# Linear attention and a folded feed-forward layer: four more slots in the first pass, weights staged more sparsely

## What was changed

The second pass begins in slot 28 instead of 24, so four more key tiles (24 to 27) are worked in the first pass, and only 28 to 31 are left for the second, in its slots s = 6 to 9 as before. The fold's two products start in slots 12 and 20 instead of 8 and 16; the query steps of the first pass start in 12 instead of 11; the key-value pieces of the first sequence start in slot 22 instead of 19. Blocks of weight rows are staged and centred in two slots of three up to slot 11 and in each of slots 12 to 19. The value weight and the second auxiliary weight are loaded in slot 9 instead of at the start. The number of slots grows from 59 to 63. No computation is added or taken away.

```diff
--- before.py
+++ after.py
@@ -20,25 +20,32 @@
 EPS_LN = 1e-5
 EPS_ATTN = 1e-6
 ALPHA = 0.125
-B0 = 24
+B0 = 28
 SLOTS = B0 + NG + 3
-FIRST_Q = 8
-FIRST_P = 16
+FIRST_Q = 12
+FIRST_P = 20
+FIRST_KV = 22
 NSTAGE = 2 * NCH
+CENTRED_IN = (1, 2, 4, 5, 7, 8, 10, 11, 12, 13, 14, 15, 16, 17, 18, 19)
 
 
 def k_tile(T):
 
-    if 0 <= T < B0 + 4:
+    if 0 <= T < B0:
         return T
-    return T - 2 if B0 + 6 <= T < B0 + 10 else None
+    return T - 6 if B0 + 6 <= T < B0 + 10 else None
+
+
+def centred_at(T):
+
+    return CENTRED_IN.index(T) if T in CENTRED_IN else None
 
 
 def q_at(T):
 
     s = T - B0
-    if 11 <= T < 23:
-        return [T - 11]
+    if FIRST_Q <= T < FIRST_Q + 12:
+        return [T - FIRST_Q]
     if s in (4, 5):
         return [2 * s + 4, 2 * s + 5]
     return [s + 8] if 8 <= s < 24 else []
@@ -64,7 +71,8 @@
 
     s = T - B0
     if T < B0:
-        return 0, [2 * (T - 19), None, 2 * (T - 19) + 1] if 19 <= T < 23 else [None] * 3
+        n = 2 * (T - FIRST_KV)
+        return 0, [n, None, n + 1] if 0 <= n < NCH else [None] * 3
     return 1, {12: [None, 0, 1], 13: [2, None, 3], 14: [4, None, 5], 15: [6, 7, None]
                }.get(s, [None] * 3)
 
@@ -185,7 +193,7 @@
             return ps_t[g % 2]
         if g < B0:
             return ps_t[0]
-        return ps_th[1 if g in (B0, B0 + 6) else 0]
+        return ps_th[1 if g == NG - 2 else 0]
 
     def ps_turn2(g):
 
@@ -358,12 +366,13 @@
                 b = den_at(T - 1)
                 if b is not None:
                     keep(b)
-                if 3 <= T + 3 < NSTAGE:
-                    stage(T + 3)
-                if T == NSTAGE - 2:
+                n = centred_at(T)
+                if n is not None and n + 3 < NSTAGE:
+                    stage(n + 3)
+                if n == NSTAGE - 2:
                     load_bias()
-                if T in (NSTAGE, NSTAGE + 1):
-                    load_b(T - NSTAGE)
+                if T in (FIRST_P, FIRST_P + 1):
+                    load_b(T - FIRST_P)
                 if T == B0 - 1:
                     load_b(2)
                 if b is not None:
@@ -482,16 +491,17 @@
             e.memset(ones_b[:], 1.0).then_inc(g_const, 1)
             big("a1", big_a1, a1_d)
             load("wq", wq_b[:], wq_d)
-            load("wv", wv_b[:], wv_d)
-            big("a2", a2_b, a2_d)
             e.wait_ge(g_const, 2)
             norm1(0)
             for T in range(SLOTS):
                 s = T - B0
                 if T < B0 and k_tile(T + 1) is not None:
                     norm1(k_tile(T + 1))
-                if T < NSTAGE:
-                    centre(T)
+                if centred_at(T) is not None:
+                    centre(centred_at(T))
+                if T == 9:
+                    load("wv", wv_b[:], wv_d)
+                    big("a2", a2_b, a2_d)
                 if s - 3 == NG - 1:
                     mean4()
                 for g in b_tiles(T - 1)[1:]:
@@ -521,7 +531,7 @@
             k_free = [None]
 
             def t1(g):
-                s = g - B0 if g < B0 + 4 else g + 2 - B0
+                s = g + 6 - B0
                 e.wait_ge(g_xn, g + 1)
                 if g >= NT:
                     e.wait_ge(a_xt, g)
@@ -531,16 +541,11 @@
                     e.wait_ge(a_gt, 1)
                 elif g == 19:
                     e.wait_ge(a_kvt, 1)
-                elif 19 < g < B0:
-                    e.wait_ge(a_kv, 2 * (g - 19))
+                elif FIRST_KV < g < B0:
+                    e.wait_ge(a_kv, min(2 * (g - FIRST_KV), NCH))
                 elif g >= B0:
-                    if s < 3:
-                        e.wait_ge(v_p, 2 * NCH)
-                    else:
-                        e.wait_ge(a_t, s - 2)
-                    if s == 1:
-                        e.wait_ge(a_den, 2)
-                    elif g == B0 + 6:
+                    e.wait_ge(a_t, s - 2)
+                    if g == NG - 2:
                         e.wait_ge(v_t2, s - 1)
                 for c in range(NCH):
                     i = e.transpose(chunk(ps_turn(g), c), chunk(xn_b[g % 3], c), eye_b[:])
@@ -548,8 +553,8 @@
 
             def t2(g):
                 e.wait_ge(g_xn2, g + 1)
-                if g in (0, 7):
-                    e.wait_ge(a_xt, B0 + g if g else B0 + 1)
+                if g == 7:
+                    e.wait_ge(a_xt, NG - 1)
                 if g < 2:
                     e.wait_ge(v_p, 2 * NCH)
                 elif g < NT:
@@ -607,7 +612,7 @@
 
                 e.wait_ge(a_kvt, seq + 1)
                 if seq == 0:
-                    e.wait_ge(a_xt, NT + 4 + c // 2)
+                    e.wait_ge(a_xt, FIRST_KV + 1 + c // 2)
                     if c == 0:
                         e.wait_ge(g_w, NSTAGE)
                 n = seq * NCH + c
@@ -695,7 +700,7 @@
             def ffn_half(g, h, b, u):
                 if h == 0:
                     e.wait_ge(*turned2(g))
-                    if u is not None and u != B0 + 6:
+                    if u is not None and u != NG - 2:
                         e.wait_ge(a_xt, u + 1)
                     if b is not None and b < 6:
                         e.wait_ge(a_den, b + 1)
@@ -1100,8 +1105,8 @@
                     phi_q(q_at(T)[0])
                 if b_tile(T - 1) is not None and s - 1 >= NT and s - 1 != NG - 2:
                     xn2t(s - 1)
-                if T < NSTAGE:
-                    weight_sums(T)
+                if centred_at(T) is not None:
+                    weight_sums(centred_at(T))
                 if kvs[1] is not None:
                     kv_out(seq, kvs[1])
                 for g in b_tiles(T)[:1]:
```

## What the kernel has to compute

```python
def reference(x, Wq, Wk, Wv, Wo, weight, aux1, aux2, bias):
    # attention, 16 heads of 64; phi = elu + 1
    h = layernorm(x)
    q, k, v = heads(h) @ Wq, heads(h) @ Wk, heads(h) @ Wv
    kv, z = phi(k).T @ v, phi(k).sum(rows)         # over all 2048 rows
    ctx = (phi(q) @ kv) / (phi(q) @ z + 1e-6)
    x = x + layernorm(merge(ctx) @ Wo)
    # feed-forward
    h = layernorm(x) @ weight @ aux1 @ aux2
    return x + layernorm(tanh(h + bias))
```

## Baseline

| what | us |
|---|---|
| time, median of 3 runs | 496.86 (496.31 to 497.88) |
| profiled execution, span of its slowest core (core 7) | 493.5 |
| spans of the eight cores | 488.8 to 493.5 |
| TensorE / ScalarE busy | 408.4 (83%) / 349.7 (71%) |
| GpSimd / VectorE busy | 307.1 (62%) / 285.5 (58%) |
| VectorE waiting for x, first 75 us (10 times) | 25.0 |
| cast of the transposed tile, slots 9 and 10 (fold, no query step) | starts 69.20 and 74.25, step 5.05 |
| the same, slots 15 and 16 (fold and query step) | starts 105.41 and 111.48, step 6.07 |
| square of the attention output, two slots later on (query step, no key tile) | starts 313.13 and 321.78, step 8.65 |

### Profiler output for the unedited kernel

One profiled execution on the slowest core, in us unless ns is written; L12 is line 12 of the kernel. 1 busy time (PEld: TensorE's weight loads), 2 busy tenths in 40 slices (PEclk: granted clock), 3 DMA queues, 4 the chain that ended last, 5 costly groups with the idle time before them and its releaser, 6 DMA issues.

```text
span 493.5 us, 10228 instructions; the slowest of 8 cores (488.8 to 493.5 us)
## 1 busy us (share of the span) xinstructions
PE 408.4 (83%) x3008; PEld 207.2 (42%) x3008; DVE 285.5 (58%) x343; ACT 349.7 (71%) x494; POOL 307.1 (62%) x489
## 2 busy tenths in 40 slices
PE   0435498998889878995989989998999989989973
PEld 0334355554444443542444434443444444444430
DVE  2354567889689945556666684774544455252323
ACT  1576667996778554876568868886888886766663
POOL 4567665885143655567788684676576676667654
PEclk9999999999999998999899989999999999999986
DMA  7999996563252246335422622552652743653204
GB/s 175 270 243 264 251 262 206 173 172 129 71 149 87 87 133 170 129 115 141 159 105 90 172 88 98 153 180 88 159 186 88 183 159 139 153 194 120 86 0 170
DMA packets 29877, 73.98 MB, mean 150 GB/s; under 512 B 4480, under 2 KB 12800, under 8 KB 29824
## 3 DMA queue, kind: packets, MB, share of 16 engines
q1 hardware_dynamic: 22848, 51.85, 34.3%
q10 hardware_dynamic: 4608, 16.78, 10.0%
q0 software_dynamic: 2368, 4.72, 6.6%
HBM read 60.88 MB, written 16.91 MB: 158 GB/s over the span
## 4 chain that ended last, share of the span: by engine, by line
PE 33%; issue 21%; POOL 16%; DVE 10%; ACT 9%; DMA 8%; POOLq 1%; ACTq 1%; DVEq 0%; SPq 0%
PE PS_H L519 13%; PE PS_A L519 8%; POOL r_s L407 6%; DMA first<-x 5%; POOL ve_s L405 5%; PE PS_G L519 4%; PE PS_K L519 4%; DVE big_aq L864 4%; DMA xb_b<-wt 3%; POOL big_aq L478 2%; ACT exq_b L996 2%; POOL mb_s L473 2%; DVE kf_b L796 2%; ACT junk_b L1063 1%; PE PS_A L546 1%
## 5 line engine op out<-in xcount | busy, mean ns | idle before, releaser
L519 PE MATMUL PS_H<-big_wt,xn2t_b 128*128 128x512 bf16 x432 | 101.8, 384 | 1.1 <-DVE xn2t_b L804 0.7
L407 POOL TENSOR_TENSOR r_s<-ve_s,pw_s 128x1 f32<-128x1 f32 x128 | 80.9, 632 | 19.3 <-POOL ve_s L405 0.4
L405 POOL TENSOR_SCALAR ve_s<-ss_s 128x1 f32<-128x1 f32 x96 | 31.3, 326 | 66.1 <-ACT junk_b L1063 46.6
L1063 ACT ACTIVATE junk_b<-big_aq,nm_s 128x1024 bf16<-128x1024 f32 x32 | 36.7, 1147 | 44.7 <-DVE big_aq L864 44.4
L519 PE MATMUL PS_A<-big_a,qf_b 128*128 128x512 bf16 x256 | 62.4, 394 | 6.8 <-DVE big_aq L864 6.8
L864 DVE SCALAR_TENSOR_TENSOR big_aq<-PS_A,r_s,xb_b 128x1024 f32<-128x1024 f32 x24 | 30.8, 1283 | 53.9 <-POOL r_s L407 53.9
L519 PEld LDWEIGHTS PS_H<-big_wt,xn2t_b 128*128 128x128 bf16 x432 | 41.2, 99 | 48.4 <-issue 5.5
L796 DVE SCALAR_TENSOR_TENSOR kf_b<-ex_b,kf_b 128x1024 bf16<-128x1024 bf16 x32 | 46.2, 1443 | 12.7 <-ACT ex_b L986 12.2
L871 DVE SCALAR_TENSOR_TENSOR big_aq<-big_aq,r_s 128x1024 f32<-128x1024 f32 x31 | 39.6, 1277 | 20.0 <-POOL big_aq L449 20.0
L811 DVE SCALAR_TENSOR_TENSOR qf_b<-exq_b,qf_b 128x1024 bf16<-128x1024 bf16 x32 | 45.9, 1435 | 4.5 <-ACT exq_b L996 4.4
L405 POOL TENSOR_SCALAR ve_s<-ag_s 128x1 f32<-128x1 f32 x32 | 15.7, 491 | 52.7 <-DVE ag_s L789 52.0
(11 more groups left out here) (112 smaller groups left out, 783.7 us busy)
## 6 DMA issues: line engine op xcount, KB each, us to landing
first<-x ACTq DMA_DIRECT2D x32, 512.0 KB, 5.5
xb_b<-x SPq DMA_DIRECT2D x32, 512.0 KB, 3.4
y<-big_aq SPq DMA_DIRECT2D x31, 512.0 KB, 2.7
rdbc_b<-rden_scratch SPq DMA_DIRECT2D x16, 512.0 KB, 6.9
xb_b<-wt SPq DMA_DIRECT2D x8, 512.0 KB, 12.7
xb_b<-wo SPq DMA_DIRECT2D x8, 512.0 KB, 8.4
big_a<-a POOLq DMA_DIRECT2D x1, 2048.0 KB, 42.2
big_aq<-a POOLq DMA_DIRECT2D x1, 2048.0 KB, 74.3
```

The source lines that it names most:

```text
L405: small(e.tensor_scalar(ve, var, scale, float(EPS_LN), ALU.mult, ALU.add))
L407: return e.tensor_tensor(dst, ve, pw_s[:], ALU.pow)
L519: return e.matmul(out, lhsT, rhs, start=start, stop=stop, skip_group_check=True)
L1063: e.activation(junk(), x1_b[g % 5], AF.Square, bias=nm1_s[:, g:g + 1], accum_out=ss_s[j][:, 1:2]).then_inc(a_s3, 1)
```

## A guess before measuring

It took data to bound the early slots, and TensorE with the small-operation chain through GpSimd and ScalarE the second pass. +10.5 - 5 - 6 - 1 = -1.5 us gave about 495.4 us, range 488.5 to 502.

## On the chip

Change in run time: +3.0%.

The changed kernel took 512.68 us (509.31 to 514.51), the kernel before 496.59 us beside it; the ratio is 1.0297, with a 95% interval of 1.0267 to 1.0327. It is slower by 16.1 us.

A forecast was written before the change was run, and what follows sets the result against it.

The forecast's parts named there:

- +10.5 us for the early slots: First pass before the fold: twelve slots at about 4.85 us, 58.2 us instead of 47.7 us for eight.
- -5 us for the fold: Sixteen fold slots: 105.5 us instead of 110.4 us, with key-value extraction off query-step slots and lighter last four slots.
- -6 us for four second-pass slots: First four second-pass slots, without their key tiles: about 32 us instead of 38.05 us.
- -1 us for the next: Second-pass slot 4, which ended the fourth key tile: nearly 1 us less.
- The mechanism named: Early slots: a third of the weight rows and the second auxiliary weight removed, so data-paced slots shorten to about 4.85 us.
- its rival: Early slots stay at 5.4 us, costing 17 us, time about 502 us; slower by over 0.3% had chance 0.32.
- its two reasons: Early slots: first auxiliary weight still fills the queues up to slot 5; the second comes in at slot 9.
- priced at 5.05 us against 6.07 us: Last four fold slots: no query step, so 5.05 us each against 6.07 us.
- the prediction had let these stay: Second pass after slot 4: later slots and the tail keep their time.
- The prediction's 8 us for each slot: First four second-pass slots: each near 8.0 us without its key tile's transposes, products, norm and exponentials.

## Review

### Why the prediction was wrong

The prediction was 495.4 us, within 488.5 to 502; the kernel takes 512.7 us. Its sum was +10.5 us for the early slots, -5 us for the fold, -6 us for four second-pass slots and -1 us for the next, -1.5 us in all. The trace (mean of the cores, 15.8 us more) has +17.6, +0.9, -4.6 and +1.2 us (from the fifth slot on), and +0.7 us ahead of the first cast. The steps that failed are two prices above all: the length of an early slot, 5.4 us and not 4.85 us, and the shorter fold, which did not come.

**Main cause.** The second pass was delayed by more than it was shortened. Four key tiles were moved out of slots where they cost 0 to 2.6 us each into slots of their own, 4.3 us or more each. With the start of the second pass moved from slot 24 to 28 and nothing else changed, the kernel took 512.71 us against 495.81 us before, as much as with the whole change (512.68 us). In the changed kernel itself the second pass started 19.3 us later (mean of the cores), and its first four slots took 33.5 us instead of 38.1 us. TensorE's busy time did not move (409.5 against 408.4 us): the same work with 16 us more idle time around it.

**Twelve early slots at 4.85 us, +10.5 us.** They took 64.5 us, 5.4 us each, so the term was +17.6 us. The mechanism named (less data, shorter slots) holds only from slot 7 on, where five slots took 23.5 us, 4.7 us each (29.3 us with the weight rows and the second auxiliary weight loaded as before). Slots 0 to 6 took 40.9 us, as before (41.1 us). There the first auxiliary weight is still being loaded, for 41.5 us, and an x load beside it takes 11.2 us; the missing third of the weight rows and the missing second auxiliary weight, which had been queued behind the first, ease that by only 0.8 us. With only one eighth of the first auxiliary weight loaded, and used for all eight partial products, the x load took 5.5 us, the seven slots 34.0 us, and the kernel 502.08 us. The prediction had this as its rival (early slots at 5.4 us, +17 us) and had the size right, but set the resulting time at 502 us since the other terms were wrong as well. Of its two reasons the first held; the second weight, which comes in at slot 9, did not show there: slots 9 to 11 took 5.2, 4.4 and 5.2 us.

**Sixteen fold slots shorter by 5 us.** They grew by 0.9 us, 112.7 to 113.6 us up to the first square of the attention output. Two things that the term left out show in the trace. First, the entry: before, the cast of tile 24 stood inside the first attention product, 1.67 us ahead of the square; now the cast of tile 27 is 8.0 us ahead of it (186.72 to 194.74), since a first-pass slot has to run out before attention starts (for tile 23, the last of the first pass before, it was 8.9 us). The prediction compared cast with cast up to a cast that belonged to the second pass, and so counted an overlapped slot as a whole one. Second, the extraction of the key-value product: slots 23, 24 and 25 with it took 8.3, 7.3 and 7.2 us, although the last two hold no query step, which had been priced at 5.05 us against 6.07 us. The step of 5.1 us was reached in one slot only, 26, which has no piece of that product. The first fold slot took 9.2 us, against 8.2 us before. On three of the eight cores two further slots were longer, by 3.3 us together; on the other five the stretch took 112.4 us.

**Four second-pass slots shorter by 6 us, and 1 us in the next.** The four gave 4.6 us and slot 4 gave 0.7 us (12.1 to 11.4 us), but from slot 4 on the pass grew by 1.2 us in all, 0.6 us each in slots 5 and 11; the prediction had let these stay. The step s = 0 to 1 went from 7.9 to 7.8 us: without a key tile it lasts as long, because the chain of product (3.6 us), square (1.0 us), GpSimd (0.8 us) and residual (1.3 us) over one PSUM buffer sets it. The prediction's 8 us for each slot was near for three of the four (7.8, 7.6 and 8.7 us) and missed the step s = 1 to 2, 9.4 us: the attention product of s = 2 ran at a lower granted clock, 5.5 us on average in place of 3.6 us. With only the tiles of s = 2 and 3 taken out, the four slots took 32.8 us, so the two others cost next to nothing where they stood (about 0.3 us each, an estimate with the effect of the clock taken out). That kernel took 502.89 us, +7.1 us.

**Not the cause: sparser weight rows, later second auxiliary weight.** With both put back as before under the late fold and the late second pass, the kernel took 514.40 us, 1.7 us more than the changed kernel (3.5 us in the mean span). They helped a little.

**Left open.** They save 6.5 us in the early slots and 3.5 us at the end. 1.9 us of the difference are the longer fold, most of it on three cores whose GpSimd normalization took 2.0 to 3.0 us in two places instead of 1.2 us; the cause of that is open, as is that of the first cast, 0.7 us later, and of the 0.6 us in slots 5 and 11 of the second pass. Nor was a second PSUM buffer for the attention of the first sequence tried, which the chain above suggests.

### What to carry to other kernels

Before work is moved out of a full stage into an emptier one, price it at both ends by the length of the slot, not by the busy time: what does the slot that loses it wait for without it, and does the work get a slot of its own at the other end? Here a key tile was worth 0 to 2.6 us where it stood and 4.3 us or more, bound by a chain of latencies, where it went. And a load that is taken away from a full queue only helps in the stretch in which it was in flight; one that stood behind another, longer load had not been what the early slots waited for.

### What the runs showed of the hardware

The granted clock of TensorE fell where only key tiles ran. Kernel with the start of the second pass moved and nothing else, windows over slots 25 and 26, and over the entry to the second pass (busy us and instruction counts of TensorE, its weight loads, VectorE, ScalarE, GpSimd, then granted clock, DMA share, GB/s):

```profile
177.00:185.00 8.00, 4.87 (x77) 3.87 (x74) 4.16 (x5) 5.06 (x6) 4.17 (x5) 0.50 0.39 131
...
190.00:195.00 5.00, 5.00 (x16) 1.77 (x15) 1.22 (x1) 0.74 (x1) 0.00 (x0) 0.65 0.00 0
```

A clock of 0.50 is the level of 1.2 GHz of the two (1.2 and 2.4). TensorE was busy for only 4.87 of the 8.00 us in these slots, and the first attention product then took 5.67 us. In the changed kernel the same shows at s = 2, behind a wait of 2.84 us: a granted clock of 0.55 from 206 to 213 us, and 6.55 us for 16 matmuls that take 3.61 us at s = 3. The kernel before has it at the same place, so it is no cost of the change alone:

```profile
187.47 3.46 PE L519 MATMUL PS_A<-big_a,qf_b 128*128 128x512 bf16 x8 [3.59 <-DVE big_aq L864]
...
191.21 1.89 PE L519 MATMUL PS_A<-big_a,qf_b 128*128 128x512 bf16 x8
```

The page TensorE: Matmul & The Clock Gate of the Trainium skill (Wait — 56ns, not 53.3ns?) gives 426.7 ns from start to start at the lower and 215.7 ns at the upper level for 512 columns. The traces agree. At the upper level 16 matmuls take 3.61 us, the last of them 0.38 us by itself, so (3.61 - 0.38) / 15 = 215 ns; at the lower level, on core 5 of the kernel before, eight take 3.57 us, the last 0.63 us by itself, so (3.57 - 0.63) / 7 = 420 ns.

The row of the granted clock is not enough by itself. In the changed kernel it shows 1.00 from 14 to 44 us and from 44 to 79 us, yet eight transposes took there what they took at a granted 0.50 in the kernel with the second pass moved alone, 1.01 us, against 0.61 us later. The changed kernel in slot 11, and in slot 13:

```profile
72.78 1.01 PE L551 MATMUL PS_A<-eye_b,xn_b 128*128 128x128 bf16 x8 [0.17 <-issue]
...
86.53 0.61 PE L551 MATMUL PS_A<-eye_b,first 128*128 128x128 bf16 x8
```

The kernel before has the 1.01 us in its slots 0 to 8 and 0.61 us from slot 9 on. In these traces TensorE's products are slower in the slots that give it little to do, and a slot bound by a chain through those products pays for it.
